# Probability transposes done two heads at a time, in odd steps and two PSUM banks

**Profiler page.** How to read it: one execution, slowest core, us unless ns; L and a number is a source line. 1 busy time by engine, 2 the same in 40 slices (tenths; PEclk the granted TensorE clock), 3 DMA queues, 4 the chain that set the end, 5 groups by cost and what they waited for, 6 DMA issues and landing times. The chain is left out here.

```text
span 2418.9 us, 51286 instructions
## 1 busy us (share of the span) xinstructions
PE 2331.7 (96%) x17786; PEld 2099.4 (87%) x17786; DVE 1458.7 (60%) x4641; ACT 1158.7 (48%) x3819; POOL 853.9 (35%) x838
## 2 busy tenths in 40 slices
PE   4999999999999999999958999999999999999999
PEld 4888888888888888888747999999999999999998
DVE  3667677776666666676637555555555555555554
ACT  2666666666676676666736222222222222222222
POOL 5767767767667667677410000000000000000000
PEclk9999999999999999999979999999999999999999
DMA  5887788887888887888823100010011000100100
GB/s 156 143 156 144 142 155 142 145 157 142 149 153 142 149 147 141 156 140 148 125 90 116 36 36 22 33 36 36 18 36 36 31 23 36 36 27 27 36 36 18
DMA packets 97411, 223.52 MB, mean 92 GB/s; under 512 B 16512, under 2 KB 21120, under 8 KB 96640
## 3 DMA queue, kind: packets, MB, share of 16 engines
q1 hardware_dynamic: 97152, 220.20, 45.6%
HBM read 85.92 MB, written 33.55 MB: 49 GB/s over the span
## 5 line engine op out<-in xcount | busy, mean ns | idle before, releaser
L958 ACT ACTIVATE th<-gu_ps 128x256 f32<-128x256 f32 x384 | 148.0, 385 | 766.1 <-PE gu_ps L1142 766.1
L1142 PE MATMUL gu_ps<-ffn_xt_hi,ffn_hi 128*128 128x256 f32 x3072 | 500.0, 285 | 8.6 <-issue 5.2
L1142 PE MATMUL gu_ps<-ffn_xt_lo,ffn_hi 128*128 128x256 f32 x3072 | 493.0, 283 | 0.0
L1142 PEld LDWEIGHTS gu_ps<-ffn_xt_hi,ffn_hi 128*128 128x128 f32 x3072 | 444.1, 190 | 39.3 <-issue 9.6
L408 ACT ACTIVATE prob<-prob,neg_max 128x128 f32<-128x128 f32 (+1 forms) x1024 | 452.5, 445 | 20.5 <-DVE neg_max L578 20.3
L1052 DVE SCALAR_TENSOR_TENSOR silu<-th,gu_ps 128x256 f32<-128x256 f32 x384 | 161.8, 421 | 493.0 <-ACT th L958 493.0
L1142 PEld LDWEIGHTS gu_ps<-ffn_xt_lo,ffn_hi 128*128 128x128 f32 x3072 | 423.7, 191 | 0.0
L938 POOL TENSOR_TENSOR ffn_rstd<-ffn_var_eps,ffn_minus_half 128x2 f32<-128x2 f32 x32 | 22.7, 709 | 1094.1 <-DVE ffn_var_eps L1034 1094.1
L423 ACT ACTIVATE probt<-probt_ps 128x384 f32<-128x384 f32 x384 | 188.8, 492 | 350.9 <-PE probt_ps L767 348.9
L578 DVE CUSTOM_DVE_ANT_0 prob<-score_ps,mask_sb 128x128 f32<-128x128 f32 (+1 forms) x1024 | 319.6, 349 | 21.5 <-PE score_ps L752 21.2
L1154 PE MATMUL down_ps<-ffn_hi,hid_lo 128*128 128x512 f32 x768 | 304.7, 397 | 0.0
(11 more groups left out here) (103 smaller groups left out, 5131.9 us busy)
## 6 DMA issues: line engine op xcount, KB each, us to landing
k_stack<-kt_hi SPq DMA_DIRECT2D x256, 128.0 KB, 4.2
q_stack<-qt_hi SPq DMA_DIRECT2D x256, 128.0 KB, 6.0
ctx_raw<-in_ctx_t SPq DMA_DIRECT2D x32, 512.0 KB, 5.6
x_raw<-in_x SPq DMA_DIRECT2D x32, 512.0 KB, 6.7
k_stack<-kt_lo SPq DMA_DIRECT2D x128, 128.0 KB, 4.6
q_stack<-qt_lo SPq DMA_DIRECT2D x128, 128.0 KB, 6.8
x_res<-in_x SPq DMA_DIRECT2D x32, 512.0 KB, 7.0
x_scratch<-x_res SPq DMA_DIRECT2D x32, 512.0 KB, 3.1
```

The costliest lines, as they stand in the source:

```text
L958: nc.scalar.activation(th[:, k % 2, :], gu_ps[k % 3][:, 0:S], ACT.Tanh, scale=0.5 * DEQ).then_inc(tanh_done, 1)
L1142: last = nc.tensor.matmul(gu_ps[k % 3][:, w * S:(w + 1) * S], weights[:, k, w, i * P:(i + 1) * P], xt[:, b.c, i, :], start=(n == 0), stop= ...
```

**Old kernel.**

| what | value |
| --- | --- |
| median device time | 2422.27 us |
| profiled execution, its own time | 2420.72 us |
| span of its trace | 2418.9 us |
| TensorE matmul busy, 300 to 1100 us | 794.11 of 800 us |
| VectorE busy, same stretch | 558.88 us |
| ScalarE busy, same stretch | 551.02 us |
| GpSimd busy, same stretch | 555.04 us |
| granted TensorE clock, same stretch | 1.00 |

**Reference program.**

```python
x = x + tanh(g_xattn) * attention(layernorm(x), ctx, ctx, mask, Wq, Wk, Wv, Wo, bo)
x = x + tanh(g_ffn) * ffn(layernorm(x), w_gate, w_up, w_down)

def attention(Q, K, V, mask, ...):
    q, k, v = heads(Q @ Wq.T), heads(K @ Wk.T), heads(V @ Wv.T)
    q, k = apply_rope(q), apply_rope(k)
    scores = einsum('bnhd,bmhd->bhnm', q, k) / sqrt(32)     # pad mask and causal mask
    attn = softmax(scores)
    out = einsum('bhnm,bmhd->bnhd', attn, v)
    return out.reshape(b, s, d) @ Wo.T + bo

def ffn(x, w_gate, w_up, w_down):                          # int weights times 1/127
    return (silu(x @ wg.T) * (x @ wu.T)) @ wd.T
```

**Modification.** TensorE transposes no probabilities in even steps and those of heads s - 3 and s - 2 in odd steps, even heads into one bank, odd heads into another. A transpose now waits for the copy of two heads before it instead of one. The second bank comes from the products, which keep one bank and wait for the output before to have been scaled. ScalarE copies its heads of the pair in odd steps; VectorE copies its head (every fourth) in step 3 of four instead of step 2.

```diff
-        probt_ps = pb("probt_ps")
-        out_ps = [pb(f"out_ps{n}") for n in range(2)]
+        probt_ps = [pb(f"probt_ps{n}") for n in range(2)]
+        out_ps = pb("out_ps")
...
             # ScalarE
                 for s in range(H):
-                    copy_probt(*b.head(s - 2))
+                    if s % 2:
+                        for h in (s - 3, s - 2):
+                            copy_probt(*b.head(h))
...
             # VectorE
                     mask_scores(b, s)
-                    copy_probt(*b.head(s - 2))
+                    if s % HG == 3:
+                        copy_probt(*b.head(s - 3))
...
             # TensorE, transpose_probs
-                last_b, last_h = b.head(h - 1)
+                last_b, last_h = b.head(h - 2)
...
                 for k in range(3):
-                    last = nc.tensor.transpose(probt_ps[:, k * P:(k + 1) * P], prob[:, h % 4, k * P:(k + 1) * P], identity[:, :])
+                    last = nc.tensor.transpose(probt_ps[h % 2][:, k * P:(k + 1) * P], prob[:, h % 4, k * P:(k + 1) * P], identity[:, :])
...
             # TensorE, products
-                pe.wait_ge(out_scaled, b.count(KT, g - 1))
+                pe.wait_ge(out_scaled, b.count(KT, g))
...
-                bank = out_ps[g % 2]
+                bank = out_ps
...
             # TensorE, body
                     score(*b.head(s + 1))
-                    transpose_probs(*b.head(s - 2))
+                    if s % 2:
+                        for h in (s - 3, s - 2):
+                            transpose_probs(*b.head(h))
```

More of the change, by code:

```diff
@@ L422, in copy_probt @@
                 act.wait_ge(prob_transposed, b.count(H, h + 1))
-                nc.scalar.activation(probt[:, h % 8, :], probt_ps[:, 0:3 * P], ACT.Copy).then_inc(probt_copied_act, 1)
+                nc.scalar.activation(probt[:, h % 8, :], probt_ps[h % 2][:, 0:3 * P], ACT.Copy).then_inc(probt_copied_act, 1)
             def round_x(b, u):
@@ L456, in copy_rcp @@
                 act.wait_ge(pv_done, b.count(HG, g + 1))
-                nc.scalar.activation(rcp_across[:, :], out_ps[g % 2][:, S:2 * S], ACT.Copy).then_inc(rcp_copied, 1)
+                nc.scalar.activation(rcp_across[:, :], out_ps[:, S:2 * S], ACT.Copy).then_inc(rcp_copied, 1)
             def round_out(b, g):
@@ L588, in copy_probt @@
                 dve.wait_ge(prob_transposed, b.count(H, h + 1))
-                nc.vector.tensor_copy(probt[:, h % 8, :], probt_ps[:, 0:3 * P]).then_inc(probt_copied_dve, 1)
+                nc.vector.tensor_copy(probt[:, h % 8, :], probt_ps[h % 2][:, 0:3 * P]).then_inc(probt_copied_dve, 1)
             def invert_sums(b, g):
@@ L604, in scale_out @@
                 dve.wait_ge(rcp_copied, b.count(HG, g + 1))
-                nc.vector.tensor_tensor(out_sb[:, g % 2, :], out_ps[g % 2][:, 0:S], rcp_across[:, :],
+                nc.vector.tensor_tensor(out_sb[:, g % 2, :], out_ps[:, 0:S], rcp_across[:, :],
                                         ALU.mult).then_inc(out_scaled, 1)
```

**Outcome.** The edit hardly moved the run time (+0.48%).

The changed kernel takes 2432.24 us, the median of 5 runs (2431.81 to 2433.34), against 2421.96 us for the kernel before in the same comparison: ratio 1.0048, 95% interval 1.0034 to 1.0061, slower by 10.3 us. The profiled execution took 2433.34 us, with a span of 2431.5 us. The second phase did not change in length: its first transposes start at 1258.6 us before and at 1271.3 us after, 12.7 us later in these two executions, and the spans differ by 12.6.

A forecast was written before the change was run, and what follows sets the result against it. TensorE was taken as the bound of the attention half, busy 794.11 of 800 us. 2422.3 us before, plus 12.5 for the longer pause, minus 3 for switches, gave about 2431 us, range 2413 to 2443.

The forecast's parts named there:

- The mechanism of the pause: Step 6, attention half: TensorE waits for ScalarE's copy of v; copies of heads 2 and 3 both ahead lengthen that wait.
- the smaller terms: Attention half: 3 us saved on TensorE's matmul/transpose switches; VectorE's moved copies and the single product bank have steps to spare.
- that term: TensorE's pause in step 6 grows by one ScalarE copy, 0.39 us in each of 32 batches, 12.5 us.
- Saving on the switches: TensorE, attention half: fewer fp32r matmul/fp32 transpose round trips, 256 in all, at most 8 us saved, counted as 3 us.
- The way to the other side: First matmul behind a transpose group: 0.08 us real switch cost, 256 times, saves 20 us, about 2414 us; chance of faster 0.23.

**Why the prediction was right.**

The forecast was 2431 us, slower by a longer pause of TensorE; 2432.24 us was measured, 10.3 us above the kernel before. The mechanism of the pause held, with its size; the smaller terms did not, and that the sum came so close is in part luck.

- **The main cause.** The kernel lost 10.3 us because ScalarE copies two transposed heads, and not one, between the paired transposes of step 5 and its copy of v, for which TensorE already waited in step 6 of every batch. In the trace that wait grew from 8.0 to 18.2 us. With only the copy of head 3 moved behind the copy of v, and the transposes left in pairs, the kernel took 2421.61 us, a ratio of 1.0003 (0.9994 to 1.0013) to the kernel before, and the wait was 7.6 us. With the transposes put back to one head a step and all else of the change kept, it took 2414.94 us and waited 8.1 us: it is not the order of the copies as such, but that head 2 is transposed a step later, so its copy no longer fits into ScalarE's idle time before step 5's transposes arrive.
- **The size of that term.** The forecast took 0.39 us a batch, one copy's pitch on ScalarE, 12.5 us in 32 batches. As forecast, the copies began no earlier and no later: 0.87 us behind the scores of step 5, against 0.86 before; from there to the copy of v ScalarE ran 3.12 us instead of 2.76. Moving the copy of head 3 behind the copy of v gave back 0.36 us in steps 6 and 7 of a batch (6.279 - 5.916), 10.6 us in the whole time.
- **Saving on the switches.** The forecast counted 3 us saved by halving the round trips between fp32r matmuls and fp32 transposes. The batch saved nothing. Six transposes in a row take 595.91 - 595.01 - 0.23 = 0.67 us against 0.71 for twice three, but in an even step of the changed kernel the first projection matmul follows the scores directly, and the second starts 0.29 us behind it (597.25 to 597.54) instead of 0.23 to 0.24. The 0.05 us lost there eats what the pair saves. Outside steps 6 and 7 the batch became 0.13 us longer, 4.2 us in 32. With the pause removed from both kernels, by copying v ahead of the exponentials of step 6, they took 2405.83 us unpaired and 2407.66 us paired. Why a projection's second matmul starts late when it follows the scores was not tried.
- **What the forecast left out.** Two banks for the transposes take away waits at both ends of the attention phase: idle time before the transposes 8.7 us before, 2.0 after, against which the idle time before the scores rose from 2.8 to 6.4 us. In the two profiled executions, whose spans differ by 12.6 us, the 29 batches in the middle lost 14.2 us and the rest gained 1.5, with 1.8 gained in the first batch alone. The medians differ by 10.3 us and not 12.6, and no trace shows where those 2.3 us lie. The gain at the ends stands where the forecast had its 3 us of switches, so the sum came out for a partly wrong reason: the batch lost 0.48 us and not only the 0.39 of the copy.
- **The way to the other side.** The forecast's strongest case for a faster kernel was that the longer first matmul behind a group of transposes (0.48 against 0.40 us) is a real cost of the switch, worth 20 us. The two kernels without the pause refute it, since the paired one is not the faster. Counted from start to start, three transposes and that matmul take no longer than their own spacings, 0.59 us for 3 times 0.12 and once 0.23, in the kernel before.
- **The pause was worth more than the trace called it.** The profile shows 0.26 us of idle time a batch before the change and 0.60 after. Taking the pause away, by copying v before the exponentials, shortened steps 6 and 7 by 0.46 us (5.929 - 5.468) and 0.77 us (6.279 - 5.511), and the kernels by 14.6 and 24.6 us. The difference between pause and gain is about the same in both, 0.20 and 0.17 us, so it hardly entered the forecast of the change.

**What to carry to other kernels.**

Pairing work on the bounding engine hands its consumer two jobs at once, later than the first could have been had; look for the consumer's next deadline behind them, and check whether it already ends a wait. Before a change of grouping for the sake of switches, count what follows what in the steps that are left without the group. A short wait that recurs in every batch is found in one row and can be the cheaper thing to remove: copying v before the exponentials, in the kernel before, brought 14.6 us.

**What was not expected of the hardware.**

A pause of TensorE cost about 0.2 us more than its idle time in the profile. A 128x512 matmul shows 0.39 us (the profile models its end), while matmuls of that shape in a row start 0.23 us apart; when the next instruction has to wait, the 0.16 us that the two would share are lost as well. In the changed kernel the last projection matmul starts at 598.47 and the transposes of x at 599.46: 0.99 us instead of 0.23 is a loss of 0.76 us, where the wait's row says 0.60. The Trainium skill, page "TensorE: Matmul & The Clock Gate", section "Step-by-step: what each phase is for", states that the drain of one matmul overlaps the fill of the next; the two spacings here agree with that, 0.39 us shown for one against 0.23 us from start to start.
